# Count products of two graph layers: float32 against float32r with y in a high and a low part

**Trace summary.** One profiled execution on the slowest core, in us unless ns is written; L12 is line 12 of the kernel. 1 busy time (PEld: TensorE's weight loads), 2 busy tenths in 40 slices (PEclk: granted clock), 3 DMA queues, 4 the chain that ended last, 5 costly groups with the idle time before them and its releaser, 6 DMA issues. The chain is left out here.

```text
span 2751.3 us, 50173 instructions
## 1 busy us (share of the span) xinstructions
PE 2287.4 (83%) x10903; PEld 1804.4 (66%) x10904; DVE 1492.0 (54%) x3027; ACT 1242.6 (45%) x2503; POOL 710.1 (26%) x720
## 2 busy tenths in 40 slices
PE   1688876898989887998489499995999945999995
PEld 0344443666666664887477388884888844888884
DVE  7799975898988888434633644543011253111113
ACT  1799942777777773232234122343224331222221
POOL 0000010777777770200174311000100006002013
PEclk9899998999999999999589699997999957999998
DMA  5421222777777771000267322212222106556555
GB/s 194 205 76 74 77 79 72 212 213 213 213 212 213 213 213 43 27 0 0 76 213 210 95 68 72 70 50 66 68 69 74 43 2 210 203 201 230 187 200 175
DMA packets 183753, 353.15 MB, mean 128 GB/s; under 512 B 55330, under 2 KB 138583, under 8 KB 178967
## 3 DMA queue, kind: packets, MB, share of 16 engines
q1 hardware_dynamic: 130296, 199.20, 22.1%
q0 software_dynamic: 45520, 145.80, 18.4%
q10 hardware_dynamic: 7888, 7.60, 0.8%
HBM read 275.19 MB, written 77.31 MB: 128 GB/s over the span
## 5 line engine op out<-in xcount | busy, mean ns | idle before, releaser
L2370 PE MATMUL gnn_p<-gnn_y,gnn_counts_wide 128*128 (+1 forms) x2500 | 554.0, 381 | 2.7 <-DVE R_kept L2252 2.6
L2370 PEld LDWEIGHTS gnn_p<-gnn_y,gnn_counts_wide 128*128 128x128 f32 x2500 | 473.3, 191 | 69.3 <-DVE R_kept L2252 6.7
L856 POOL DMA_INDIRECT kv_pair<-kv,gather_idx x448 | 425.8, 950 | 150.2 <-issue 103.3
L2175 ACT CAST gnn_counts_wide<-gnn_counts 128x1664 f32<-128x1664 uint16 x100 | 157.8, 1579 | 388.3 <-PE gnn_p L2370 369.2
L956 PE MATMUL p_edge_q<-QX_kept,onehot_turned 128*128 x904 | 264.1, 415 | 60.4 <-ACT onehot_turned L919 55.7
L2008 ACT ACTIVATE experts_hidden<-experts_p_hidden,experts_pack 128x256 f32<-128x256 f32 x290 | 134.3, 473 | 337.7 <-PE experts_p_hidden L2049 337.7
L2049 PE MATMUL experts_p_hidden<-experts_turned,experts_pack 128*128 128x256 f32 x1160 | 263.9, 383 | 2.1 <-DVE experts_turned L1939 1.2
L2058 PE MATMUL experts_p_y<-experts_pack,experts_hidden 128*128 128x256 f32 x1160 | 262.7, 382 | 0.9 <-ACT experts_hidden L2008 0.7
L956 PEld LDWEIGHTS p_edge_q<-QX_kept,onehot_turned 128*128 128x128 f32 x904 | 155.2, 191 | 164.8 <-issue 149.4
L2049 PEld LDWEIGHTS experts_p_hidden<-experts_turned,experts_pack 128*128 128x128 f32 x1160 | 222.8, 192 | 33.6 <-issue 2.8
L564 PE MATMUL adj_p<-adj_onehot_src,adj_onehot_key 128*128 128x416 f16 x1200 | 233.8, 346 | 6.5 <-DVE adj_onehot_src L538 4.5
(11 more groups left out here) (390 smaller groups left out, 3212.3 us busy)
## 6 DMA issues: line engine op xcount, KB each, us to landing
experts_pack<-experts SPq DMA_DIRECT2D x29, 2052.0 KB, 8.5
gnn_counts<-adj SPq DMA_DIRECT2D x400, 104.0 KB, 2.2
adj<-adj_counts SPq DMA_DIRECT2D x100, 208.0 KB, 1.9
experts_rows<-slots_in SPq DMA_DIRECT2D x60, 256.0 KB, 5.9
experts_rest<-experts SPq DMA_DIRECT2D x59, 130.0 KB, 7.9
slots_out<-experts_y ACTq DMA_DIRECT2D x29, 256.0 KB, 2.8
slots_out<-experts_y SPq DMA_DIRECT2D x29, 256.0 KB, 8.1
kv_pair<-kv,gather_idx POOLq DMA_INDIRECT x448, 3.8
```

The source lines that it names most:

```text
L856: pool.indirect_dma_start(kv[r][:, j, :], None, a["kv"], bass.IndirectOffsetOnAxis(ap=idx[r][:, j:j + 1], axis=0)).then_inc(kv_in[r], 16)
L2175: act.copy(wide[b][:], raw[r][:].rearrange("p q s -> p (q s)")).then_inc(wide_ready, 1)
L2370: mm = pe.matmul(bank[:, off:off + D], wide[b][:, j * P:(j + 1) * P], y[:, at(n), :].squeeze(1), start=first and off == 0, stop=last and ( ...
```

**Old kernel.**

| | us |
|---|---|
| median of 3 executions | 3127.89 |
| lowest, highest | 3121.77, 3129.02 |
| span of the profiled execution | 2751.3 |
| its own time beside the span | not given by the page |
| graph layer 0, first to last count product | 1559 to 1862 |
| graph layer 1, first to last count product | 1899 to 2198 |

**Computes.**

```python
def _gnn_layer(x, row, col, W, b, g, beta):
    n = x.shape[0]
    neigh = x[col]
    agg = jax.ops.segment_sum(neigh, row, num_segments=n)
    deg = jax.ops.segment_sum(jnp.ones((row.shape[0],), x.dtype), row, num_segments=n)
    deg = jnp.maximum(deg, 1.0)[:, None]
    h = (x + agg / deg) @ W.T + b
    mu = jnp.mean(h, axis=-1, keepdims=True)
    var = jnp.mean(jnp.square(h - mu), axis=-1, keepdims=True)
    hn = (h - mu) * jax.lax.rsqrt(var + EPS) * g + beta
    return jax.nn.silu(hn)
```

**Change tried.** Count products become float32r products. y is split: `yhi`, written by DVE as float32r from a float32 copy, and `ylo` = y - yhi, written by POOL as float32r. In each step all products with `yhi` come first, then all with `ylo`, into the same PSUM sums. The widened counts are float32r too. Counts from 4096 on are split in two rows: up to HEAVY = 12 source rows that have so many incoming edges (`EDGES_IN`, an added column of ones in the attention's sums) are found in a new chain ahead of the logits (`Heavy`), their counts are loaded, split and written back in `experts` of layer 0 (low 12 bits in the row, the rest in one of 12 spare rows), and in each graph layer DVE copies their turned z into the spare rows (`fill_spares`) before the last tile's product with W.

Around it: y is copied out of PSUM by ACT instead of DVE, DVE rounds it; the turned z of all tiles is kept; y runs two tiles ahead instead of one; the first half's steps on TensorE are written out 25 times instead of looped; column sums are made in uint16 from `raw` instead of from `wide`, so that loads wait for them; they are copied to float32 before the degrees; widening and sums take 1536 of 1664 columns in the first half; in `take_half` all sums come first and then all statistics.

```diff
+F32R = mybir.dt.float32r
+VWC = VW + 1
+EXACT = 4096
+HEAVY = E // EXACT
+SPARE_ROW = (NT - 1) * P + SPARE
...
-                mm = pe.matmul(pA[q][:, 0:VW], oh[r][:, j, :], wv[r % 4][:, j, :], start=(j == 0), stop=(j == GT - 1))
+                mm = pe.matmul(pA[q][:, 0:VWC], oh[r][:, j, :], wv[r % 4][:, j, :], start=(j == 0), stop=(j == GT - 1))
...
+        @block.gpsimd
+        def _(pool):
+            pool.tensor_copy(k["EDGES_IN"][:], ACC[:, 0:NT, VW])
...
+class Heavy:
...
+    def vector(self, dve):
+        dve.tensor_scalar(self.flag[:], k["EDGES_IN"][:], float(EXACT), None, ALU.is_ge).then_inc(self.flagged, 1)
...
+        dve.wait_ge(self.counted, 1)
+        link(dve.tensor_tensor_scan(self.rank[:], self.pS[:, 0:NT], self.nought[:], 0.0, ALU.add, ALU.add))
...
+        link(dve.tensor_tensor(self.pick[:], self.pick[:], self.number[:].unsqueeze(1).to_broadcast(wide), ALU.mult))
+        dve.tensor_reduce(self.mine[:], self.pick[:], AX.X, ALU.add).then_inc(self.picked, 1)
+        dve.wait_ge(self.summed, 1)
...
+        link(dve.tensor_scalar(k["HEAVY_ROWS"][:], self.none[:], -1.0, None, ALU.add))
+    def tensor(self, pe):
...
+        pe.wait_ge(self.picked, 1)
+        pe.matmul(self.pS[:, NT:NT + HEAVY], ones, self.mine[:], start=True, stop=True).then_inc(self.summed, 1)
+def heavy_row(nc, eng, k, h):
+    return eng.value_load(k["HEAVY_ROWS"][0:1, h:h + 1], min_val=0, max_val=NT * P - 1)
...
         def _(pe):
+            heavy.tensor(pe)
             logits.tensor(pe, x_ready)
...
         def _(dve):
+            heavy.vector(dve)
...
+                for h in range(HEAVY):
+                    row = heavy_row(nc, sp, k, h)
+                    sp.dma_start(k["HEAVY_COUNTS"][NQ * h:NQ * (h + 1), 0, :],
+                                 counts_of_row(nc, a, row)).then_inc(heavy_in, 16)
             sp.wait_ge(order.ready, 1)
...
+            if not layer:
+                sp.wait_ge(heavy_split, 2)
+                for h in range(HEAVY):
...
+                    sp.dma_start(counts_of_row(nc, a, row), k["HEAVY_COUNTS"][own, 0, :]).then_inc(heavy_out, 16)
+                    sp.dma_start(counts_of_row(nc, a, SPARE_ROW + h), k["HEAVY_COUNTS"][own, 1, :]).then_inc(heavy_out, 16)
+                sp.wait_ge(heavy_out, 32 * HEAVY)
...
+                dve.wait_ge(heavy_in, 16 * HEAVY)
+                dve.tensor_scalar(counts[:, 1, :], counts[:, 0, :], (1 << 16) - EXACT, None,
+                                  ALU.bitwise_and).then_inc(heavy_split, 1)
...
+            yhi, ylo = sb("y_high", [P, NT, D], F32R), sb("y_low", [P, NT, D], F32R)
...
+            wide = [sb(f"counts_wide{b}", [P, HS], F32R) for b in range(2)]
+            total = [sb(f"column_sums{h}", [P, HS], U16) for h in range(2)] if layer == 0 else None
...
+                def load(g, n, r, h):
+                    sp.wait_ge(wide_ready, g + 1)
+                    if layer == 0:
+                        sp.wait_ge(summed, g + 1)
...
+                def take_y(n, r):
+                    act.wait_ge(y_done, n + 1)
...
+                    act.copy(y[r][:], pY[:, 0:D]).then_inc(y_ready, 1)
+                copy_turned(0)
+                copy_turned(1)
+                take_y(0, 0)
+                widen(0, 0, 0, 64, 0)
+                copy_turned(2)
+                take_y(1, 1)
+                def first_half(n, low, i):
+                    if holds(n, NT - 2):
+                        widen(n + 1, (low + 1) % RING, (low + 1) % 2, 64 * i + turn_of(low + 1), 0)
+                    if holds(n, NT - 4):
+                        take_y(n + 2, (low + 2) % RING)
+                        copy_turned(n + 3)
...
+                def round_y(n, r):
+                    dve.wait_ge(y_ready, n + 1)
+                    dve.tensor_copy(yhi[:, at(n), :], y[r][:].unsqueeze(1)).then_inc(high_ready, 1)
+                def fill_spares():
+                    dve.wait_ge(zT_ready, NT)
+                    for h in range(HEAVY):
+                        row = heavy_row(nc, dve, k, h)
+                        ins = dve.tensor_copy(zT[:, :, SPARE_ROW + h:SPARE_ROW + h + 1], zT[:, :, at(row)])
+                    ins.then_inc(spares_ready, 1)
+                def add_up(g, r, turn, h):
...
+                        dve.tensor_tensor(total[h][:, 0:cols], total[h][:, 0:cols],
+                                          raw[r][:].rearrange("p q s -> p (q s)")[:, 0:cols], ALU.add).then_inc(summed, 1)
...
-                        if j:
-                            spread_of(j - 1)
-                    spread_of(count - 1)
+                    for j in range(count):
+                        spread_of(j)
...
+                def split_y(n, low, i):
+                    pool.wait_ge(high_ready, n + 1)
                     pool.wait_ge(z_ready, n + 1)
+                    pool.tensor_tensor(ylo[:, at(n), :], y[low % RING][:].unsqueeze(1), yhi[:, at(n), :].bitcast(F32),
+                                       ALU.subtract).then_inc(low_ready, 1)
+                    pool.tensor_tensor(R[:, at(n), :], y[low % RING][:].unsqueeze(1), brows[:, 0:1, :],
+                                       ALU.add).then_inc(biased, 1)
...
+                    if n == NT - 1:
+                        pe.wait_ge(spares_ready, 1)
...
+                    for part in (yhi, ylo):
+                        if h == 0 and part is ylo:
+                            pe.wait_ge(low_ready, n + 1)
+                        for j in range(HALVES[h][1]):
...
+                            mm = pe.matmul(bank[:, off:off + D], wide[b][:, j * P:(j + 1) * P], part[:, at(n), :].squeeze(1),
+                                           start=first and off == 0 and part is yhi,
+                                           stop=last and part is ylo and (off == D or j + 1 == HALVES[h][1]))
                     mm.then_inc(wide_used, 1)
...
+                def first_half(n):
+                    if n + 2 < NT - 1:
+                        times_w(n + 2)
+                    if n + 3 < NT:
+                        turn(n + 3, (n + 1) % 2)
+                    if n == NT - 2:
+                        times_w(NT - 1)
+                    sum_up(n, n, 0, n % 2, n == 0, n == NT - 1)
...
+                for n in range(NT):
+                    first_half(n)
+                degrees(0)
```

More of the change, by code:

```diff
@@ L1470, in ffn, with counts_of_row @@
+def heavy_row(nc, eng, k, h):
+    return eng.value_load(k["HEAVY_ROWS"][0:1, h:h + 1], min_val=0, max_val=NT * P - 1)
+def counts_of_row(nc, a, row):
+    why = "a row lies within the matrix"
+    w = nc.s_assert_within(row >> (WD.bit_length() - 1), 0, NW - 1, skip_runtime_bounds_check_because=why)
+    d = nc.s_assert_within(row & (WD - 1), 0, WD - 1, skip_runtime_bounds_check_because=why)
+    return a["adj"][at(w), :, at(d), :].squeeze(2).squeeze(0)
 def ffn(k):
@@ L1478, in ffn @@
         early = 12
+        heavy = Heavy(k, s)
         normed = s.enter_context(nc.semaphore("normed"))
@@ L1986, in _ @@
             over_blocks(dve, step)
-            parts = (add_first, add_second) if layer else (add_first, add_second, spread_of)
-            for n in range(NT + len(parts) - 1):
-                for late, part in reversed(list(enumerate(parts))):
+            sums_of = (add_first, add_second) if layer else (add_first, add_second, spread_of)
+            for n in range(NT + len(sums_of) - 1):
+                for late, part in reversed(list(enumerate(sums_of))):
                     if 0 <= n - late < NT:
@@ L2138, in gnn_layer, with holds, over_middle @@
             pT, pY, pD = pB[6], pB[7], pB[7]
-            def by_four(eng, h, step_of):
-                with eng.Fori(0, NT // 4) as i:
+            def holds(n, most):
+                return not isinstance(n, int) or n <= most
+            def over_middle(eng, lo, hi, step_of):
+                turns = (hi - lo) // 4
+                with eng.Fori(0, turns) as i:
                     for c in range(4):
-                        step_of(NT * h + 4 * i + c, 4 * i + c, (NT * h + c) % RING, (NT * h + c) % 2, False)
-                step_of(NT * h + NT - 1, NT - 1, (NT * h + NT - 1) % RING, (NT * h + NT - 1) % 2, True)
+                        step_of(4 * i + lo + c, lo + c, i)
+                for n in range(lo + 4 * turns, hi):
+                    step_of(n, n, 0)
             @block.sync
@@ L2262, in _, with first_half @@
                     dve.wait_ge(cleared, 2)
-                take_y(0)
-                with dve.Fori(0, (NT - 3) // 2) as i:
-                    for c in range(2):
-                        n = 2 * i + c
-                        take_y(n + 1)
-                        make_z(n + 3, (c + 1) % 2)
-                        add_up(n, 0, c)
-                for n in range(NT - 3, NT):
-                    if n + 1 < NT:
-                        take_y(n + 1)
-                    add_up(n, 0, n % 2)
+                round_y(0, 0)
+                make_z(3, 1)
+                add_up(0, 0, 64, 0)
+                round_y(1, 1)
```

(27 more changed lines are left out.)

194 lines of the change are left out of this document (108 added, 86 removed).

**Estimate beforehand.** TensorE's products were taken to bound both graph layers. Saving 250 less 3.2 (half boundary), 3.4 (layer starts), 6 (spare rows), 3.4 (finding heavy rows) and 0.5 (attention) gives 233.5 us off the median 3127.89: 2894, range 2865 to 2960.

**After the run.** New time over old: 0.9367, so faster.

| | before | changed |
|---|---|---|
| median, us | 3126.53 | 2926.28 |
| lowest to highest | 3121.77 to 3129.02 (4) | 2914.66 to 2932.49 (4) |
| ratio, with its 95% interval | | 0.9367 (0.9336 to 0.9399) |

A forecast was written before the change was run, and what follows sets the result against it.

The forecast's parts named there:

- Products: Count products in the graph layers: each falls from 216 to 116 ns, the load setting the pace; 250 us saved.
- Rival A: Count products: the load cannot run under a float32r product, so each costs 225 ns; 3157 us; 5%.
- B: Count products: float32r operands stream at half speed, 213 to 216 ns each, so the saving is gone; 3135 us; 4%.
- D: Count products: pace 130 to 150 ns from issue, register addresses or instruction supply; 2930 to 2980 us; 13%.
- E: Count products: pace 109 ns, as the load is quicker than the degree products showed; 2877 us; 17%.
- No other engine late: Graph layers: ACT, SP's loads, DVE and POOL stay covered by TensorE's shorter steps, 3.86 us first half, 3.02 second.
- the ring's stall: Half boundary of layer 0: the ring of four loads stands until DVE has done its statistics, about 1.3 us.
- Rival C: First half of layer 0: DVE and POOL set the pace, 4.2 to 5.0 us a step; about 2912 us; 17%.
- Half boundary and starts: Graph layers: the half boundaries cost 3.2 us (0 to 10), later first products at the layers' starts 3.4 (0 to 8).
- Spare rows: Before the last product with W: DVE's twelve row-number reads stop TensorE 3 us in each layer, 6 us (0 to 12).
- Experts of layer 0: Start of the experts: SP's 12 reads and loads, about 1.2 us each, cost nothing, up to 8 if cover is short.
- The carry-over: Whole kernel: the 376.6 us between the profiled span, 2751.3 us, and the median stay unchanged.

**Why the prediction was right, and where its terms were off.**

Two profiles whose attention loops happened to be alike (3.74 us a step), before once more and the changed kernel once more, give the account by stage, read from the timelines' first and last records:

| stage | before | changed | difference |
|---|---|---|---|
| up to the attention loop | 480.4 | 481.7 | +1.3 |
| attention loop | 833.7 | 834.6 | +0.9 |
| its end to the logits' first product | 265.3 | 267.6 | +2.3 |
| logits to the first turning of layer 0 | 319.8 | 337.8 | +18.0 |
| graph layers, to the last count product | 646.7 | 424.2 | -222.5 |
| from there to the end | 606.2 | 605.7 | -0.5 |
| span | 3152.1 | 2951.6 | -200.5 |

**What bounds the kernel** was read rightly: TensorE in both layers, before and after, but for the stop. Undoing the products alone lengthens the layers by 218.5 us (642.7 against 424.2), 21 less than pitch times number. Both parts of the 21 are in the timelines: 12.4 us of the stop, which longer steps hide, and 8.9 us that the first steps of the second halves wait less.

**Products.** Forecast 116 ns, measured 120: 2500 x (216 - 120) = 240 us, 10 short. The mechanism was the one named, a load of four-byte weights hidden under the pass and setting a floor (112 to 114 ns with half the columns). The 116 was itself too high: it came from the records of the loads, and the products that they belong to stand 112 ns apart. So the larger of load and pass is 8 ns too low and not 4, and two errors partly cancelled; that is luck. Rival A is refuted: load and pass together would be 225. The rule of the Trainium skill that it came from (TensorE: Matmul & The Clock Gate, What overlaps and what doesn't) does not hold for these products: their loads lie in the same rows as the product before, and the measured 120 ns is no sum of the two. On the load itself the Trainium skill spoke against the full gain (TensorE: Matmul & The Clock Gate, Weight-path perf modes: no fast load for FP32), and the trace agrees: with half the columns the load still costs what the degree products showed. Rivals B, D and E are refuted by the same rows.

**No other engine late.** Right. ACT did turn up as a releaser of TensorE in a second half, which the forecast had named as a sign of being wrong: once, for 1.10 us. That is the ring's stall, which stands in the sum with 1.3, and no pace; with half the products left out both halves ran faster still. ACT's widening took 1.47 us, as forecast from the earlier trace rows, and POOL's two operations 0.74 and 1.45, the second at twice its price beside DVE's sums. The column sums were cheaper than the float price put on them, for they now add uint16:

```profile
1977.71 0.74 POOL L2503 TENSOR_TENSOR gnn_y_low<-gnn_y,gnn_y_high 128x256 f32 x1 [1.81 <-DVE gnn_y_high L2362]
1977.76 1.51 DVE L2376 TENSOR_TENSOR gnn_column_sums<-gnn_column_sums,gnn_counts 128x1536 uint16<-128x1536 uint16 x1
1978.41 1.45 POOL L2505 TENSOR_TENSOR R_kept<-gnn_y,gnn_brows 128x256 f32 x1
```

They take 1.51 us beside POOL, where 1.74 to 2.4 had been reckoned. Rival C never came near.

**Half boundary and starts.** The boundary of layer 0 took 10.83 in the first profile (forecast 10.5), the ring's stall 1.26 (1.3). In the two profiles of the table TensorE's first count products came 1.6 and 2.3 us later after the first turning (1.7 each). Step by step through both layers there, 240 us were won by the pitch; 3.9 were lost at the starts, 12.4 to the spare rows, and 5 in the second halves, mostly in their first steps, where 3.2 had been put. And 4.1 were won that the forecast did not have: the first step of a layer and the last steps of its first half shortened by more than their products. That leaves 222.8; the layers gained 222.5.

**Spare rows: mis-sized, 12.4 to 13.5 instead of 6.** The forecast had 0.57 us for a read and its arithmetic; a read with its copy takes 0.735, twelve of them 8.8 us:

```profile
1985.15 0.17 DVE L2368 COPY gnn_z_turned<-gnn_z_turned 128x2 f32 x1 [0.57 <-issue]
1985.88 0.17 DVE L2368 COPY gnn_z_turned<-gnn_z_turned 128x2 f32 x1 [0.56 <-issue]
```

So the stop is 4.4 us and not 3. The rest, 3 us in layer 0 of the first profile, is what the forecast didn't have at all: after the stop TensorE runs at a granted clock of 0.53 for 6.5 us.

**Experts of layer 0: the step that failed.** Twelve reads and loads on SP had been put at 1.2 us each and at nothing on the path (0 to 8). They took 68 us in both profiles of the changed kernel, with the loads of the experts' first rows queued behind them; 18 us of it stayed on the path. The unit price was nearly right: the same loads take 1.45 us each in the stage of the logits. What was missing is that in most executions SP's queue is slowed in the stretch of POOL's scatter, and the first profile of before, from which the price came, hardly shows that. Moving the loads gave the time back. Where they happened to run at their price in the same place, the stretch was 4 us longer than before, within the 0 to 8 that had been allowed.

**Heavy and attention.** 2.3 us against 3.4, and 0.9 against 0.5, both within what two profiles can tell. That DVE sets the loop's pace was read from the first profile, where its four operations of a step take the whole 2.51 us; in the others they take the same 2.51 of 3.7, so there something else holds the loop up, too.

**The carry-over.** "376.6 us unchanged" was right in its sum and wrong in its place. It was not around the span. Between the two profiles of before lie 400.8 us: 273 in the attention loop, 75 between logits and layer 0, 52 behind the layers. It stayed, because the change leaves the loop as it was. Had the change been to the loop, the forecast would have been worthless. That the total could be added up this way was luck.

The differences, 10 for the pace, 6 for the spare rows, 2 for the second halves, 18 for the heavy loads, less 4 for the steps that shortened by more than their products, make 32 of the 33 us that the forecast had too much. The range of 2865 to 2960 was wide enough for them.

**What to carry to other kernels.**

Where TensorE is busy throughout, the pitch between records decides. Here it was the larger of load and pass with 8 ns added; take the load's price from the distance between products with one column. Twelve small reads of registers are a chain, and here twelve reads and loads on SP went from 17 to 70 us with the stage and the execution: cost them again in the stage in which they will stand, and put them where the queue was seen quiet. If a profile's span is far from the timed median, find out where the rest lies before carrying it over.

**What the runs showed of the hardware that was not expected.**

- A float32r product of 128x128 counts and 256 columns goes at 120 ns at the upper clock, where a float32 one takes two records of 216; with 128 columns it is 112 to 114, the distance of float32 products of one column. The same weights twice in a row save nothing.
- On SP and ACT, and less often on POOL's queue, in the stretches of POOL's gathers and scatters, some instructions take 0.70 us each, moves and additions of registers among them (33 ns otherwise). One profile of the twelve here was nearly free of it, and in two others it spared the twelve loads. What causes it stays open.
- With products of 128 columns the granted clock fell to 0.50 in layer 1's second half and stayed there for 110 us, though TensorE was busy without a break in them; with 256 columns, in the changed kernel, it was 1.00 there (2247 to 2310 us).
